# A gated slot attention layer on eight cores: the gates' product in the projections' banks, and the weight casts in other steps

## The edit

The gates' product is numbered among the projections, takes its turn in their two banks and runs ahead of the transposition of the normalized output. The running sum over it stays in bank 7, behind the wait for VectorE. The 32 casting transfers go from steps 1 to 16 (two a step, ahead of the load of x) to steps 3 to 23 (one a step up to 12, then two, behind it). Wk is loaded in halves, Wf between them, and the gates of units 0 and 1 follow the twelfth column block. v of unit 0 goes into step 0. The eight pieces of WO get a place each; GpSimd scales four and VectorE four, all in step 0. SyncE loads the decays behind the load and the transposition of x. The identity matrix is loaded first, with a semaphore of its own.

```diff
 # numbering of the products; groups(n) now gives (m, j)
+    for n in range(NU):
+        for m, j in groups(n):
+            NO["qk", m, j] = len(NO)
+        for m in ((0, 1) if n == 0 else (n + 1,)):
+            if m < NU:
+                for hf in range(2):
+                    NO["v", m, hf] = len(NO)
+        if n + 2 < NU:
+            NO["z", n + 2] = len(NO)
 # SyncE
             for i in range(8):
-                if i >= 4:
-                    e.wait_ge(s_wocast, i - 3)
-                e.dma_start(out=XS(i % 4), ...).then_inc(s_stg[i % 4], 16)
-            for n in range(4):
-                e.wait_ge(s_wocast, 5 + n)
-                e.dma_start(out=XS(n), ...).then_inc(s_xt[n], 16)
+                e.dma_start(out=WS(i), ...).then_inc(s_stg[i], 16)
...
                     e.dma_start(out=dec_h.ap()[n + 1:n + 2, :], in_=eb_u(n + 1, 127, 128)).then_inc(s_dec, 16)
-                    e.wait_ge(s_dec, 16 * (n + 1))
-                    load_decay(n + 1)
+                if n == 0:
+                    for m in range(4):
+                        e.wait_ge(s_wocp, m + 1)
+                        e.dma_start(out=XS(m), ...).then_inc(s_xt[m], 16)
...
                     x_transpose(n + 6)
+                if n and n + 1 < NU:
+                    e.wait_ge(s_dec, 16 * (n + 1))
+                    load_decay(n + 1)
 # GpSimd
+            load_half("wk", wk_h, 0, s_wk[0])
             e.dma_start(out=vb("wf", 0, 2048)...)
-            load_w("wk", wk_h, s_wk)
+            load_half("wk", wk_h, 1, s_wk[1])
...
+                if n == 0:
+                    for i in range(4):
+                        e.wait_ge(s_stg[i], 16)
+                        e.tensor_scalar(WOv(i * 1024, 1024), WS(i), vf("gcols", i % 2, 1), -1.0, ...)
...
-                if 1 <= n <= 16:      # two to_bf16 a step, ahead of load_xb
...
+                for i in (range(n - 3, n - 2) if 3 <= n < 13 else range(2 * n - 16, 2 * n - 14) if 13 <= n < 24 else ()):
+                    to_bf16(...)      # behind load_xb
 # TensorE, prologue
-                if i == 8:
+                if i == 11:
                     t.wait_ge(s_wf, 16)
                     for m in range(2):
                         gate(m, ZB[m])
-                    t.wait_ge(s_wk, 16)
...
-            t.wait_ge(s_wv, 16)
-            for hf in range(2):
-                v_half(0, hf)
 # TensorE, step n
+                if n == 0:
+                    t.wait_ge(s_wv, 16)
+                    for hf in range(2):
+                        v_half(0, hf)
...
                     v_half(n + 1, 1)
+                if n + 2 < NU:
+                    k = NO["z", n + 2]
+                    ge(t, s_pev, k - 1)
+                    gate(n + 2, PS[k % 2][:, 0:256])
                 m = n - 1
                 if 0 <= m < NU:
                     ge(t, s_oe, 2 * m + 2)
                     ...               # transpose the normalized output
-                if n + 2 < NU:
-                    ge(t, s_hva, 2 * st(n + 1))
-                    gate(n + 2, PS[7][:, 0:256])
...
                 if n + 2 < NU:
                     ge(t, s_G, n + 3)
+                    ge(t, s_hva, 2 * st(n + 1))
                     cumsum(PS[7][:, 0:256], vf("g", 0, 256))
 # VectorE: WO pieces
-                if n == 0:
-                    for i in range(4):
-                        wo_cast(i)
-                if n == 1:
-                    for i in range(4, 8):
-                        wo_cast(i)
...
+                if n == 0:            # at the end of the step
+                    for i in range(4, 8):
+                        wo_cast(i)
```

More of the change, by code:

```diff
@@ L70, in build_program @@
     at.update({"w1": 0, "xf0": 32768, "xf1": 36864, "w2": 40960, "act": 73728, "sin": 98816,
-               "theta": 77056, "xb0": 82432})
+               "theta": 77056, "xb0": 61440, "wst": 82432})
     M = nc.alloc_sbuf_tensor("M", [128, 105016], BF16)
@@ L92, in build_program @@
     XS = lambda sl: vf("xt", sl * 1024, 1024)
+    WS = lambda i: vf("xt", i * 1024, 1024) if i < 4 else vf("wst", (i - 4) * 1024, 1024)
     xfm = lambda m, dc, n=128: vb("xfm", m % 6 * 1024 + dc * 128, n)
@@ L148, in build_program @@
     NG = 4 * (NU - 4)
-    def g_lo(n):
-        return NG * min(n, NU - 1) // (NU - 1)
     def groups(n):
-        return [(18 + 2 * min(n, NU - 1) + g, 4 + g // 4, g % 4) for g in range(g_lo(n), g_lo(n + 1))]
-    def v_no(m, hf):
-        return 16 + 2 * m + hf + g_lo(m)
+        lo, hi = (NG * min(i, NU - 1) // (NU - 1) for i in (n, n + 1))
+        return [(4 + g // 4, g % 4) for g in range(lo, hi)]
+    NO = {}
+    for i in range(16):
+        NO["t", i] = len(NO)
+        if i == 11:
+            NO["z", 0], NO["z", 1] = len(NO), len(NO) + 1
+    for n in range(NU):
[7 more added lines that the diff above has]
+            NO["z", n + 2] = len(NO)
+    ALLP = len(NO)
     def qk_done(m):
-        return 16 if m < 4 else [k for n in range(NU) for k, u, j in groups(n) if (u, j) == (m, 3)][0] + 1
+        return (NO["t", 15] if m < 4 else NO["qk", m, 3]) + 1
     def k_done(m):
-        return 16 if m < 4 else [k for n in range(NU) for k, u, j in groups(n) if (u, j) == (m, 1)][0] + 1
+        return (NO["t", 15] if m < 4 else NO["qk", m, 1]) + 1
     def v_done(m):
-        return v_no(m, 1) + 1
-    ALLP = 18 + NG + 2 * (NU - 1)
+        return NO["v", m, 1] + 1
     def kt_no(n):
@@ L184, in build_program @@
         s_wf = sem("wf_load")
-        s_wq, s_wk, s_wv = [sem("wq_load%d" % i) for i in range(2)], sem("wk_load"), sem("wv_load")
+        s_wq, s_wk = ([sem("%s_load%d" % (w, i)) for i in range(2)] for w in ("wq", "wk"))
+        s_wv, s_id = sem("wv_load"), sem("identity")
         s_pre1, s_pre2 = sem("w1_to_bf16"), sem("w2_to_bf16")
-        s_stg = [sem("wo_stage%d" % i) for i in range(4)]
+        s_stg = [sem("wo_stage%d" % i) for i in range(8)]
         s_xt, s_st = [sem("xt_load%d" % i) for i in range(4)], [sem("x1_store%d" % i) for i in range(4)]
@@ L193, in build_program @@
         s_yst = [sem("y_store%d" % i) for i in range(4)]
-        s_wocast = sem("wo_cast")
+        s_wocast, s_wocp = sem("wo_cast_dve"), sem("wo_cast_pool")
         s_dec = sem("decay_store")
@@ L201, in build_program @@
         s_proj, s_pev = sem("qkv_mm"), sem("qkv_ev")
-        s_z, s_E, s_G, s_bs, s_eb, s_enb, s_ef, s_np = (sem("z_mm"), sem("exp_z"), sem("softplus"), sem("cumsum"),
-                                                        sem("eb"), sem("enb"), sem("ef"), sem("neg_p"))
+        s_G, s_bs, s_eb, s_enb, s_ef, s_np = (sem("softplus"), sem("cumsum"), sem("eb"), sem("enb"), sem("ef"),
+                                              sem("neg_p"))
         s_S, s_sm, s_pT, s_pt = sem("score"), sem("score_ev"), sem("p_t"), sem("p_t_ev")
@@ L235, in _ @@
         def _(e):
+            e.dma_start(out=IDB, in_=cidb_h.ap()).then_inc(s_id, 16)
             e.dma_start(out=TRI, in_=ctri_h.ap()).then_inc(s_const, 16)
-            e.dma_start(out=IDB, in_=cidb_h.ap()).then_inc(s_const, 16)
             e.dma_start(out=IDF, in_=cidf_h.ap()).then_inc(s_const, 16)
@@ L247, in x_transpose @@
                 if m >= 6:
-                    ge(e, s_z, m - 5)
-                    ge(e, s_proj, max(qk_done(m - 6), v_done(m - 6)))
+                    ge(e, s_proj, v_done(m - 6))
                 if m >= 8:
@@ L291, in _ @@
             for i in range(8):
-                if i >= 4:
-                    e.wait_ge(s_wocast, i - 3)
                 hvc = 2 * HSLOT[i // 2] + i % 2
-                e.dma_start(out=XS(i % 4), in_=wo_h.ap()[hvc * 128:(hvc + 1) * 128, :]).then_inc(s_stg[i % 4], 16)
-            for n in range(4):
-                e.wait_ge(s_wocast, 5 + n)
-                e.dma_start(out=XS(n), in_=x_ap[0, n * 128:(n + 1) * 128, :]).then_inc(s_xt[n], 16)
+                e.dma_start(out=WS(i), in_=wo_h.ap()[hvc * 128:(hvc + 1) * 128, :]).then_inc(s_stg[i], 16)
             for n in range(NU + 3):
                 if n == NU - 1:
-                    e.wait_ge(s_z, NU)
                     e.wait_ge(s_proj, ALLP)
@@ L313, in _ @@
                     e.dma_start(out=dec_h.ap()[n + 1:n + 2, :], in_=eb_u(n + 1, 127, 128)).then_inc(s_dec, 16)
-                    e.wait_ge(s_dec, 16 * (n + 1))
-                    load_decay(n + 1)
+                if n == 0:
+                    for m in range(4):
+                        e.wait_ge(s_wocp, m + 1)
+                        e.dma_start(out=XS(m), in_=x_ap[0, m * 128:(m + 1) * 128, :]).then_inc(s_xt[m], 16)
                 m = n + 1
@@ L355, in _ @@
         def _(e):
-            def load_w(name, h_, s):
-                e.dma_start(out=vb(name, 0, 8192).rearrange("p (dc f) -> p dc f", dc=8),
-                            in_=h_.ap().rearrange("(dc p) f -> p dc f", p=128)).then_inc(s, 16)
             def load_half(name, h_, i, s):
@@ L378, in _ @@
             load_half("wq", wq_h, 1, s_wq[1])
+            load_half("wk", wk_h, 0, s_wk[0])
```

(76 more changed lines are left out.)

## The program it belongs to

```python
q, k = silu(x @ Wq), silu(x @ Wk)          # x: [16, 2048, 1024], 4 heads of 256
v = x @ Wv
f = log_sigmoid(x @ Wf) / 8                # 4 heads of 64 slots
s = 1 - exp(f)
# step by step along the sequence, for each head:
#   hk = hk * exp(f_t) + k_t s_t^T;  p = softmax(scale * q_t hk)
#   hv = hv * exp(f_t) + s_t v_t^T;  o_t = p hv
x = layernorm(x + (o * rsqrt(mean(o*o) + eps) * g_norm_w) @ Wo)
hidden = x @ W1 + b1                       # 1024 -> 4096
q = hidden + 0.1 * quantum_phase * w_imag * sin(theta + 0.1 * hidden)
x = layernorm(x + relu(q) @ W2 + b2)
```

## The kernel as it stood

| | before |
|---|---|
| measured, median of 3 runs | 1696.79 us (1689.52 to 1698.08) |
| profiled execution, its own time | 1681.91 us |
| its span (slowest core; all: 1643.2 to 1680.4) | 1680.4 us |
| TensorE (PE) busy | 1540.5 us, 92% |
| VectorE (DVE) busy | 768.8 us, 46% |
| ScalarE (ACT) busy | 663.5 us, 39% |
| GpSimd (POOL) busy | 154.5 us, 9% |

### One profiled run, no edit

The page is one execution under the profiler, slowest core; times in us unless marked ns, Lnnn a source line. Parts: engine busy times, 40 slices in busy tenths (PEclk is TensorE's granted clock), DMA queues, the critical chain, the costliest instruction groups (busy, mean ns, idle before and its releaser), DMA issues.

```text
span 1680.4 us, 31881 instructions; the slowest of 8 cores (1643.2 to 1680.4 us)
## 1 busy us (share of the span) xinstructions
PE 1540.5 (92%) x10931; PEld 839.1 (50%) x10931; DVE 768.8 (46%) x1585; ACT 663.5 (39%) x1328; POOL 154.5 (9%) x208
## 2 busy tenths in 40 slices
PE   5788789789899999977999999999999999999997
PEld 2455566466566666642444444444444444444443
DVE  0145445556455555564524416335254263352542
ACT  2334445456555655553314224134142142331421
POOL 2012122222111111131000000000000000000000
PEclk9889889999999999998999999999999999999999
DMA  9969787998955642249521120111111201101101
GB/s 145 141 169 146 127 152 146 101 152 153 207 111 108 110 106 85 83 124 307 200 72 51 26 76 26 51 51 47 55 51 26 75 26 52 54 21 61 40 4 48
DMA packets 148316, 158.86 MB, mean 95 GB/s; under 512 B 108191, under 2 KB 115773, under 8 KB 147646
## 3 DMA queue, kind: packets, MB, share of 16 engines
q1 hardware_dynamic: 132894, 107.80, 26.4%
q0 software_dynamic: 15264, 49.03, 16.7%
HBM read 123.47 MB, written 58.75 MB: 108 GB/s over the span
## 4 chain that ended last, share of the span: by engine, by line
PE 74%; DMA 7%; issue 6%; DVE 5%; ACT 4%; SPq 3%; DVEq 1%; POOL 0%; ACTq 0%; POOLq 0%
PE ps L646 26%; PE ps L636 25%; PE ps L456 9%; PE ps L479 6%; DMA M<-wk 2%; DMA M<-x1b 2%; PE ps L471 2%; ACT L968 2%; DMA dec<-M 1%; DVE M L766 1%; SPq L259 1%; DMA M<-dec 1%; DVE M L785 1%; PE ps L445 1%; PE ps L522 1%
## 5 line engine op out<-in xcount | busy, mean ns | idle before, releaser
L636 PE MATMUL ps<-M 128*128 128x512 bf16 x2048 | 446.1, 380 | 8.4 <-DMA M<-x1b 4.6
L646 PE MATMUL ps<-M 128*128 128x512 bf16 x2048 | 443.3, 379 | 0.0
L636 PEld LDWEIGHTS ps<-M 128*128 128x128 bf16 x2048 | 200.2, 98 | 253.1 <-issue 14.3
L646 PEld LDWEIGHTS ps<-M 128*128 128x128 bf16 x2048 | 200.4, 98 | 241.6
L863 DVE SCALAR_TENSOR_TENSOR M<-M,ps 128x512 bf16<-128x512 bf16 x256 | 190.4, 746 | 255.0 <-ACT M L1020 248.7
L1020 ACT ACTIVATE M<-ps,M 128x512 bf16<-128x512 f32 x256 | 174.6, 688 | 220.3 <-DVE M L863 167.0
L456 PE MATMUL ps<-M 128*128 128x128 bf16 x3584 | 223.2, 222 | 10.7 <-issue 10.7
L456 PEld LDWEIGHTS ps<-M 128*128 128x128 bf16 x3584 | 208.9, 99 | 21.5 <-issue 21.4
L829 DVE TENSOR_TENSOR M<-ps,M 128x512 f32<-128x512 f32 x64 | 41.2, 686 | 242.4 <-PE ps L646 241.7
L479 PE MATMUL ps<-M 128*128 128x512 bf16 x512 | 134.4, 410 | 6.4 <-DVE M L673 3.2
L465 PE MATMUL ps<-M 128*128 128x512 bf16 x512 | 123.3, 385 | 3.4 <-issue 3.4
(11 more groups left out here) (108 smaller groups left out, 1299.8 us busy)
## 6 DMA issues: line engine op xcount, KB each, us to landing
M<-x SPq DMA_DIRECT2D x32, 512.0 KB, 5.9
x1tm<-M SPq DMA_DIRECT2D x32, 512.0 KB, 4.3
M<-x1tm SPq DMA_DIRECT2D x32, 512.0 KB, 3.2
y<-M SPq DMA_DIRECT2D x32, 512.0 KB, 2.6
M<-x POOLq DMA_DIRECT2D x32, 256.0 KB, 5.4
w1b<-w POOLq DMA_DIRECT2D x16, 512.0 KB, 10.3
x1b<-M SPq DMA_DIRECT2D x32, 256.0 KB, 3.4
w2b<-w POOLq DMA_DIRECT2D x16, 512.0 KB, 12.4
```

The costliest lines, as they stand in the source:

```text
L636: i_ = t.matmul(HB[g % 4], W1v(dc * 4096 + fc * 128, 128), XF(c % 2, dc * CF, CF), start=dc == 0, stop=dc == 7)
L646: i_ = t.matmul(YB[n % 2][dh], ACTB(fc * CF + tt * 128, 128), W2C(fc * 1024 + dh * 512, 512), start=fc == 0, stop=fc == 31)
```

## Timing with the edit

New time over old: 0.973, so faster.

The changed kernel takes 1651.95 us (median, 1640.16 to 1845.3), the kernel before beside it 1693.61 us. The ratio is 0.973, with a 95% interval of 0.9667 to 0.9794: 2.7% faster. The run of 1845.3 us was a disturbed one, and the ratio leaves it out.

The account below looks back on a forecast made before the run. TensorE was taken to bound both stages, held back by waits in the attention, where the change acts. Casts 25, gates' product 3 and start 3 us summed to 31 us less: 1666 us, range 1643 to 1690.

Parts of the forecast that it names:

- Casts, 25 us net: Attention steps: later casts save 36 us up to step 12, 1 us each in 13 to 15; 16 to 23 pay 14.
- SyncE's wait behind the decay store: Attention cast steps: SyncE's queue, 120.4 us behind 30 decay stores, was part of the casts' 3.7 us a step.
- The gates' product, 3 us: Attention steps: moving it, free of the state sums' wait but delaying VectorE's copy, saves 0.1 us a step, 3 in all.
- the new order: Attention steps: the gates' product, ahead of the transposition, fills the wait for the normalized output; within the gates' 3 us.
- The start, 3 us: Start: Wk in halves lets four column blocks run earlier, about 7 us saved against four WO casts on GpSimd; net 3.

## Review

### Why the prediction was right, and where it was not

The changed kernel takes 1651.95 us against 1693.61 us, a ratio of 0.973. The main cause is the later and thinner schedule of the casts, the 32 transfers of GpSimd's queue that copy W1 and W2 to bf16 in DRAM: put alone into the kernel before, it gave a ratio of 0.984, 27 us, and taken out of the changed kernel it cost 20 us (0.9846 against 0.973). The freed gates' product is second, 10 us by the slowest core (0.9792 against 0.973 with it put back), or 15 us where the old cast schedule stands in both (0.9933 against 0.9846). The start with the WO pieces is third, 11 us (0.9933 with the other two taken out). On the mean of the cores the first two, taken out singly, are near each other, 14.8 us and 12.6 us, and the intervals of the ratios 0.9846 and 0.9792 overlap, so their order rests on the metric of the slowest core.

- **The forecast of 1666 us, 31 us less, was right in direction, and the measured time lies in its range of 1643 to 1690 us.** It was 14 us too high; the saving was 42 us, 11 us more than forecast.
- **Casts, 25 us net: near the 27 us that the metric gave, but partly by luck, as its terms were wrong.** The forecast divided the time from 84.48 to 451.61 us by 15 steps, 24.5 us a step. The gates' product at 451.61 us is that of step 16, so it was 16 steps of 22.9 us, and a cast step was 2.2 us dearer than a free one, not 3.7 us. It then took 3 us off each step up to 12 and let steps 16 to 23 pay 14 us. With the schedule changed alone, steps 3 to 12 of the mean core fell by 1.3 us each, from 21.9 to 20.6 us (20.0 us in the changed kernel), steps 0 to 15 by 19.1 us in all (355.8 to 336.7), and steps 16 to 23 paid 4.3 us. Saving and payment were both put too high; on the mean core 14.8 us were left of them, not 25. The metric gained 27 us, more than the mean core's 19 us (1669.7 to 1650.4), which fits the slowest core having the most stalls in both profiled executions (26.6 and 17.9 us against means of 18.0 and 11.9).
- **SyncE's wait behind the decay store as a part of that cost: not borne out.** With the loads of the decays put back behind the store, SyncE waited 158.4 us there instead of 36.4 us, and the ratio was 0.9728, as with the change; with the old cast schedule this was not tried. What the casts cost instead is, in the largest part, stalls in which TensorE waits for no other engine and no transfer of the program: in steps 0 to 15 they fell from 16.9 us to 4.6 us on the mean core with the casts moved alone, and 27 of 29 such stalls over 1.5 us before overlap a packet of the instruction queue, so TensorE had most likely run out of instructions. In steps 3 to 12 two casts a step went with 1.05 us of stalls a step, one cast with 0.15 us. The rest of the 19.1 us is the clock: TensorE's time at half clock in steps 0 to 15 fell from 101.5 to 31.6 us and its busy time by 11.6 us, while its waits for VectorE grew by some 5 us.
- **The gates' product, 3 us: the mechanism was half right, the size wrong.** It was argued that the wait would only move from the gates to the output product, behind VectorE's copy, and it did: 33.5 us over 32 waits. Yet a step without casts went from 20.0, or 21.5 with a half-clock stretch in it, to 19.7 or 19.9 us, and what was missed is the clock. With the gates' product in the PSUM bank of the state products, TensorE stood still twice in quick succession, 1.82 us and 0.94 us, in the steps that have three instead of four products of q and k to fill the time; then the granted clock fell from 2.4 to 1.2 GHz for 3.4 us and the step took 21.8 us. The Trainium skill, "TensorE: Matmul & The Clock Gate", section "A second HAM failure mode: psum-queue depth-cycling", tells of a kernel whose short idle times between groups of matmuls let the clock swing; the step above agrees, with those two waits. In steps 24 to 30 of all cores the clock fell in 47 of the 64 steps with two such waits (four kernels with the gates in that bank) and in none of the 16 with the first alone (the gates in the projections' banks behind the transposition). Putting the gates back brought the half-clock time of steps 0 to 30 from 17.7 to 41.2 us and the mean core from 1631.8 to 1644.4 us; in the profiled executions the mean core took 16.3 us more, and TensorE's busy time in those steps grew by 12.4 us.
- **That the new order would help by filling the wait for the normalized output: wrong.** With the gates in the projections' banks but issued behind the transposition, as before, the kernel took 1637.29 us, ratio 0.9735, and steps 24 to 30 took 137.5 us, 1.1 us less than with the new order. What counts is that the gates wait for nothing of VectorE.
- **The start, 3 us: right in direction, too small.** With the gates and the casts taken back, the rest gave 11 us. The first step starts 6.7 us earlier (67.2 to 60.5 us); some 3.7 us of that are the two products of v of unit 0 (1.8 to 1.9 us each), which moved into step 0. The other part is that steps 5 to 15 run 4.8 us shorter (237.5 to 232.7), with 63.5 us less at half clock over steps 0 to 30. Four of the eight cores of the kernel before ran at half clock for 65 to 85 us, in one piece or two, between 116 and 215 us of the profiled execution. Which edit of the start took that away was not tried.

### What to carry to other kernels

Background copies in large packets can cost a tuned kernel through TensorE's own instruction supply. With two casting transfers in a step TensorE lost 1.05 us a step to such stalls, with one 0.15 us. So look for idle time in the middle of a product that the profile puts down to no other engine or transfer, see whether an instruction packet stands in it, and run such copies as thin as their deadline allows. A product that needs nothing of a slower engine should not share a PSUM bank with one that does: even where the wait only moves, two short waits close together can cost a stretch at half clock (47 of 64 steps with both waits, none of 16 with the first alone). A long wait in a DMA-issuing queue is no cost until something downstream is late for it: 158.4 us of waiting changed nothing here. And a forecast that divides a stretch by its steps must count the steps: one too few made a cast step look 3.7 us dearer than a free one instead of 2.2.

### What the runs showed of the hardware that was not expected

In the kernel before, TensorE stood for 7.53 us in the middle of a product while one instruction packet of 16 KB, which itself took 0.93 us, came in; with the old casts and the old gates but the changed start it stood for 11.64 us once. The casts then moved packets of 32 KB that took 3.3 us in the median on the slowest core and up to 10.1 us. And a step without casts lost 1.6 to 1.8 us (21.6 or 21.8 us instead of 20.0) to a half-clock stretch of 3.4 us that followed two waits of less than 2 us each, with 0.61 us of transposes between them; the first of them alone never brought it, in 16 steps, and the second alone never in 127.
